# Down projections in pairs of token tiles, with a new interleaving of the steps

### Which function is being tuned?

```python
x = x + gelu(x @ mlp_w1 + mlp_b1) @ mlp_w2 + mlp_b2
xm = _ln(x, ln2_g, ln2_b)
...
for e in range(NEXP):
    he = gelu(xm @ exp_w1[e] + exp_b1[e])
    oe = he @ exp_w2[e] + exp_b2[e]
    moe_out = moe_out + comb[..., e:e + 1] * oe
return x + moe_out
```

### Which lines change?

A down step now computes two tiles of tokens, one behind the other, into columns 0 to 191 and 192 to 383 of DB, and VectorE reads both behind the second. For the dense MLP one addition covers both tiles; for the experts two instructions, one a tile, as the weights of the mix differ. A group has ten down steps in place of twenty, and all four orders of steps are new (those of ScalarE and GpSimd are left out here). On TensorE the sequence from the peaks of the second attention on is now: peak 0, up, up, peak 1, up, less 0, peak 2, up, less 1, peak 3, less 2, down, less 3, prob 0, down, prob 1 and so on, to pv 3, down, ctx 3, back, down, out. Before it was: peak 0, down, peak 1, down, less 0, peak 2, down, less 1, peak 3, up, less 2, down, less 3, prob 0, down, up, prob 1 and so on, to down, pv 3, down, ctx 3, down, back, down, out. In the first attention TensorE now goes from v 1 over the turn of the feed-forward's norm to peak 0 and then to the first expert's up projections; before, three of these and the gate stood ahead of peak 0. Peak 3 of the first attention now has one up projection and less 1 between it and peak 2, and had less 1 and a down projection.

```diff
+PAIR = 2
...
@@ -57,8 +58,9 @@
 def down_steps():
     steps = []
     for b in range(NB):
-        for t in range(T):
-            steps += [("down", b, t)] + ([("sum", 0, t)] if b == 1 else []) + ([("total", 0, t)] if b == NB - 1 else [])
+        for i in range(T // PAIR):
+            steps += [("down", b, i)]
+            steps += [(what, 0, PAIR * i + t) for what, block in (("sum", 1), ("total", NB - 1)) if b == block for t in range(PAIR)]
     return steps
 
 
...
-DVE_ORDER = "AUAAUDDUUDADUUUUAAUAAUUAUUUAUUUAAAUADADAUADUAAUAUADUAAAUADADUAAADAAADADAAAAADAAUAUUAUDADAAUDUAAADAAAADAAAAADAADAUDDDUADUUADDDAUAA"
+DVE_ORDER = "UUUAAADUUUADUAUAAAAUUUUAUAAUAAAAAAAUUAAUUAAAADAAADUDUDAAAADUAAUDADAUAAAUUAADAAAUAAUAUADAAAAAUAUAUUAADAUAAADDDADDAAUADUU"
-PE_ORDER = "UUUUUUADDAUAADDAAAAUUAUUUUUAUUUAAUUAADAAUUADADUDAADAAAUDAAAUADAUAUAUADADUAADAUAAAAUAAUUADADAADAAUADAADUAAUAAADAAAUADADDDADADDDAAA"
+PE_ORDER = "UUAUAUUUDAAUDAAUAAAUAUUAUUUUUAAUAAAUUAADAAUAAAUAADDAUADAUAUDAUAAUAUADDAUAAAAAADAUUAUAAUAAADAADAAUAAAUAAAUAUADDADADDAADA"
...
@@ -757,20 +759,23 @@
 
             def feed_forward(g, step, b, i):
                 if step == "down":
-                    d = T * b + i
-                    dve.wait_ge(dn_done, count(dn_done, g, d + 1))
+                    d = T * b + PAIR * i
+                    dve.wait_ge(dn_done, count(dn_done, g, d + PAIR))
                     if b == 0:
                         dve.wait_ge(handoff, count(handoff, g, 1))
-                        dve.tensor_tensor(out=xf[:, i, :], in0=DB[:, 0:E], in1=xf[:, i, :],
-                                          op=ALU.add).then_inc(dn_out, 1)
+                        mine = xf[:, PAIR * i:PAIR * (i + 1), :]
+                        dve.tensor_tensor(out=mine, in0=DB[:, 0:PAIR * E].rearrange("p (t n) -> p t n", t=PAIR), in1=mine,
+                                          op=ALU.add).then_inc(dn_out, PAIR)
                     else:
                         dve.wait_ge(acc_init, count(acc_init, g, 1))
                         dve.wait_ge(comb_ready, count(comb_ready, g, 1))
-                        if any_yet(dn_out, g, d + 1 - T):
-                            dve.wait_ge(dn_out, count(dn_out, g, d + 1 - T))
-                        dve.scalar_tensor_tensor(out=xf[:, i, :], in0=DB[:, 0:E],
-                                                 scalar=comb[:, i, b - 1:b], in1=xf[:, i, :],
-                                                 op0=ALU.mult, op1=ALU.add).then_inc(dn_out, 1)
+                        for h in range(PAIR):
+                            t = PAIR * i + h
+                            if any_yet(dn_out, g, d + h + 1 - T):
+                                dve.wait_ge(dn_out, count(dn_out, g, d + h + 1 - T))
+                            dve.scalar_tensor_tensor(out=xf[:, t, :], in0=DB[:, h * E:(h + 1) * E],
+                                                     scalar=comb[:, t, b - 1:b], in1=xf[:, t, :],
+                                                     op0=ALU.mult, op1=ALU.add).then_inc(dn_out, 1)
                 elif step == "stats":
                     dve.wait_ge(dn_out, count(dn_out, g, T))
                     statistics(g, xf, f_bn, f_bn_ready, f_mv, f_stats_ready, 1)
@@ -1022,20 +1027,21 @@
                         mm = pe.matmul(dst[:, 0:NEXP], fa[3][:, tok], wgate.tail[:, :], start=False, stop=True)
                     mm.then_inc(gate_done, 1)
                 elif step == "down":
-                    d = T * b + i
+                    d = T * b + PAIR * i
                     if isinstance(g, int) and g == 0 and d == 0:
                         pe.wait_ge(w2_in, 16 * NB)
                     if d == T:
                         pe.wait_ge(lg_ready, count(lg_ready, g, 1))
                     elif any_yet(dn_out, g, d):
                         pe.wait_ge(dn_out, count(dn_out, g, d))
-                    dst, tok = DB[:, 0:E], slice(i * P, (i + 1) * P)
-                    for m in range(MH):
-                        if i == 0:
-                            pe.wait_ge(gelu_done, count(gelu_done, g, MH * b + m + 1))
-                        mm = pe.matmul(dst, hid[:, b % 2, m, tok], w2[b][:, m, :], start=(m == 0),
-                                       stop=(m == MH - 1))
-                    mm.then_inc(dn_done, 1)
+                    for h in range(PAIR):
+                        t = PAIR * i + h
+                        for m in range(MH):
+                            if t == 0:
+                                pe.wait_ge(gelu_done, count(gelu_done, g, MH * b + m + 1))
+                            mm = pe.matmul(DB[:, h * E:(h + 1) * E], hid[:, b % 2, m, t * P:(t + 1) * P], w2[b][:, m, :],
+                                           start=(m == 0), stop=(m == MH - 1))
+                        mm.then_inc(dn_done, 1)
                 elif step == "turn":
                     pe.wait_ge(n3_ready, count(n3_ready, g, 1))
                     pe.wait_ge(gelu_done, count(gelu_done, g, MH))
```

More of the change, by code:

```diff
@@ L68 @@
 AHEAD = 0
-PE_ORDER = "UUUUUUADDAUAADDAAAAUUAUUUUUAUUUAAUUAADAAUUADADUDAADAAAUDAAAUADAUAUAUADADUAADAUAAAAUAAUUADADAADAAUADAADUAAUAAADAAAUADADDDADADDDAAA"
-ACT_ORDER = "UUAAAUUUDDUUDAADDUAUAUDAUDAUAUDUDAUAAAUAUAUDADUDUUAADDAAADAUUDADAUADUAAAAUAUAAADAAUAAUAAAUUAAAUAAAAAUDADADADDUADAADAAAAAUUAADDAAA"
-DVE_ORDER = "AUAAUDDUUDADUUUUAAUAAUUAUUUAUUUAAAUADADAUADUAAUAUADUAAAUADADUAAADAAADADAAAAADAAUAUUAUDADAAUDUAAADAAAADAAAAADAADAUDDDUADUUADDDAUAA"
-POOL_ORDER = "AUUUAADADUAAAAADAAUADAUAUDAAAUAAADAADADUDAADADUAUADUAADDADAAAAUUUDUUUUUADDDAUAAAAAADDUAAUUAAADAUAADUAAAADAAADAUUAUDAAAUUUUDUUAAUD"
+PE_ORDER = "UUAUAUUUDAAUDAAUAAAUAUUAUUUUUAAUAAAUUAADAAUAAAUAADDAUADAUAUDAUAAUAUADDAUAAAAAADAUUAUAAUAAADAADAAUAAAUAAAUAUADDADADDAADA"
+ACT_ORDER = "DAUAAUUUDUUAUAAUAAUAADUAUAUDUUUDAUAAUUDDAAUAAAAAUAAAAAUADAUUAAAUUAUADAUAAUAADUADUAAAAUAAADAAUADAADAAUUAADAUUAAADAAAADDA"
+DVE_ORDER = "UUUAAADUUUADUAUAAAAUUUUAUAAUAAAAAAAUUAAUUAAAADAAADUDUDAAAADUAAUDADAUAAAUUAADAAAUAAUAUADAAAAAUAUAUUAADAUAAADDDADDAAUADUU"
+POOL_ORDER = "ADDUDUAAAUAUUAAUUDAAAAAAADAUUDUDAUUDAAAAAAAUAUADAAAUAUAUUDAUUADADUADUADAUDUAAAUAAAAAUAAUADUDAAAUUAAAADAUAAUAAAUUAAUAAUA"
 assert all(o.count("A") == len(ATT) and o.count("U") == len(UPS) and o.count("D") == len(DOWNS)
```

### Where does the old version spend its time?

One profiled execution on the slowest core, in us unless ns is written; L12 is line 12 of the kernel. 1 busy time (PEld: TensorE's weight loads), 2 busy tenths in 40 slices (PEclk: granted clock), 3 DMA queues, 4 the chain that ended last, 5 costly groups with the idle time before them and its releaser, 6 DMA issues.

```text
span 4293.3 us, 89457 instructions
## 1 busy us (share of the span) xinstructions
PE 4126.5 (96%) x37620; PEld 3508.5 (82%) x37620; DVE 2063.8 (48%) x4784; ACT 1965.3 (46%) x2522; POOL 964.0 (22%) x887
## 2 busy tenths in 40 slices
PE   4799999999999999999999999999999999999998
PEld 4688888888888888888888888888888888888887
DVE  4445545445445445445445445445445455445451
ACT  1245444444454444454444444444444444444442
POOL 1121222122222122222122222122222122221211
PEclk8699999999999999999999999999999999999999
DMA  3000000000000000000000000000000000000000
GB/s 92 5 9 2 9 9 9 8 9 1 9 9 9 9 9 1 9 9 9 9 8 2 9 9 9 9 7 3 9 9 9 9 5 5 9 9 9 9 3 6
DMA packets 40367, 40.33 MB, mean 9 GB/s; under 512 B 12064, under 2 KB 36512, under 8 KB 39968
## 3 DMA queue, kind: packets, MB, share of 16 engines
q1 hardware_dynamic: 33824, 22.03, 1.9%
q0 software_dynamic: 6144, 12.59, 1.1%
HBM read 22.02 MB, written 12.58 MB: 8 GB/s over the span
## 4 chain that ended last, share of the span: by engine, by line
PE 76%; issue 10%; POOL 6%; DVE 5%; DMA 2%; SPq 0%; ACT 0%; POOLq 0%; DVEq 0%; ACTq 0%
PE db L1036 24%; PE att L965 5%; PE att L943 5%; PE u L868 5%; PE ob L977 5%; PE u L869 4%; PE u L875 4%; PE u L872 4%; PE u L878 4%; DMA emb<-in_table,idx 2%; PE ob L983 2%; POOL emb L434 2%; POOL r L465 1%; PE att L895 1%; PE ob L953 1%
## 5 line engine op out<-in xcount | busy, mean ns | idle before, releaser
L1036 PE MATMUL db<-w,hid 128*128 128x192 f32 x7680 | 1400.8, 332 | 41.7 <-DVE xf L764 33.0
L1036 PEld LDWEIGHTS db<-w,hid 128*128 128x128 f32 x7680 | 1238.1, 190 | 127.5 <-DVE xf L764 52.2
L565 ACT ACTIVATE hid<-u,b 128x512 f32<-128x512 f32 x960 | 646.4, 689 | 906.4 <-PE u L878 622.3
L708 DVE TENSOR_REDUCE top<-att 128x12 f32<-128x1536 f32 x256 | 450.0, 1758 | 238.6 <-PE att L943 230.2
L540 ACT ACTIVATE prob<-att 128x1536 f32<-128x1536 f32 x256 | 371.5, 1451 | 352.2 <-PE att L965 351.2
L868 PE MATMUL u<-fa,w_both 128*128 128x512 f32 x960 | 438.0, 456 | 11.7 <-ACT fa L555 10.2
L502 POOL TENSOR_TENSOR xf<-xf,eb 128x192 f32<-128x192 f32 x128 | 75.6, 591 | 1413.3 <-DVE xf L771 1413.3
L771 DVE SCALAR_TENSOR_TENSOR xf<-db,comb,xf 128x192 f32<-128x192 f32 x512 | 211.2, 413 | 368.7 <-PE db L1036 368.4
L872 PE MATMUL u<-fa,w_both 128*128 128x512 f32 x960 | 383.2, 399 | 0.0
L878 PE MATMUL u<-fa,w_tail 128*128 128x512 f32 x960 | 382.7, 399 | 0.0
L869 PE MATMUL u<-fa,w_both 128*128 128x512 f32 x960 | 381.0, 397 | 0.0
(11 more groups left out here) (187 smaller groups left out, 6562.3 us busy)
## 6 DMA issues: line engine op xcount, KB each, us to landing
out<-xf SPq DMA_DIRECT2D x128, 96.0 KB, 1.6
w<-in_exp_w SPq DMA_DIRECT2D x4, 576.0 KB, 9.7
emb<-in_table,idx POOLq DMA_INDIRECT x128
hid<-in_exp_w SPq DMA_DIRECT2D x4, 384.0 KB, 4.3
hid<-in_exp_w SPq DMA_DIRECT2D x8, 192.0 KB, 4.0
w<-in_mlp_w SPq DMA_DIRECT2D x1, 576.0 KB, 7.6
idx<-in_ids SPq DMA_DIRECT2D x32, 2.0 KB, 1.6
hid<-in_qk_w SPq DMA_DIRECT2D x2, 192.0 KB, 5.4
```

The lines of the kernel that those rows point to most:

```text
L565: act.activation(hid[:, b % 2, i, :], U[u % 2][:, :], ACT.Gelu, bias=b1[:, b, i:i + 1]).then_inc(gelu_done, 1)
L708: dve.tensor_reduce(top[:, i % 2, :].rearrange("p (j r) -> p j r", j=J)[:, :, D:D + C], A[:, :, 0:CW].rearrange("p j (c n) -> p j c n", c= ...
L1036: mm = pe.matmul(dst, hid[:, b % 2, m, tok], w2[b][:, m, :], start=(m == 0), stop=(m == MH - 1))
```

### What were the times without the change?

| | |
|---|---|
| time, median of 3 (lowest to highest) | 4286.69 us (4285.42 to 4287.87) |
| the profiled execution: its own time, its span | 4295.07 us, 4293.3 us |
| TensorE matmuls busy, weight loads busy | 4126.5 us (96%), 3508.5 us (82%) |
| VectorE, ScalarE, GpSimd busy | 2063.8 us (48%), 1965.3 us (46%), 964.0 us (22%) |
| TensorE busy in 128 us of the middle (2000 to 2128 us) | 125.33 us, granted clock 1.00 |
| TensorE idle ahead of a down projection, 330 to 4156 us | 35.6 us, of it 30.3 us ended by VectorE's line 764 |

### Faster or slower?

Change in run time: +0.4%.

The changed kernel takes 4302.86 us (4299.75 to 4308.69, median of six), the kernel before 4286.44 us: a ratio of 1.004, with a 95% interval of 1.0027 to 1.0053. The change makes the kernel slower by 0.4%.

The account below looks back on a forecast made before the run. TensorE, busy 125 of 128 us, was taken as the bound; 2.2 us removed and 2.7 us added made net +0.5 us a group, 31 groups, about +15 us, less about 2 us in the last: likeliest 4300 us, range 4245 to 4345.

Parts of the forecast that it names:

- The dense block's second downs: Dense block's downs, two and two: the second's 0.45 us wait for VectorE goes, two waits, 0.9 us a group gained.
- Ten seams: Places on TensorE where kinds of matmul change: estimated at 0.11 us each, 1.1 us a group gained with fewer down insertions.
- The wait ahead of the norm's turn: Norm's turn on TensorE: its wait of about 0.25 us was to go, with both v steps ahead of it.
- Three peaks a group with only an up and a transpose ahead of them: Next peak waits for the 1.76 us reduction behind a 1.26 us up and short transpose: some 0.4 us, 1.2 us in all.
- "Back" right behind "ctx": "Back" directly after "ctx", where work needing its product formerly started 1.30 us later without a wait: up to 0.9 us added.
- The wait of peak 0 behind the norm's turn: Peak 0 waits while VectorE does two shuffles and two v additions behind the norm: estimated 0.6 us a group added.
- The last group: Last group, which has no attention to cover its downs: gives back about 2 us.
- gains 2.2 forecast: Sum per group of what the change removes: dense downs' waits, ten seams and the wait at the norm's turn, 2.2 us.
- costs 2.7: Sum per group of the added waits: three peaks, "back" and peak 0, 2.7 us.
- Its way to the other side: VectorE reaches v additions earlier and seams cost 0.2 us: each group gains about 1.0 us, 4255 us; faster given 0.38.

### Why was the prediction right, and where its terms missed?

The prediction was 4300 us, slower, and the kernel takes 4302.86 us, against 4286.44 us before. The main cause of the outcome: every group of four sequences gained about 2.6 us of TensorE's time at the down projections and what stands around them, and lost about 3.1 us to waits of attention steps for VectorE that the down projections, now ten and not twenty, no longer cover. These steps are three peaks a group, which wait for the reduction of the peak before; peak 0 of the first attention, which waits for the v additions; and "back", which waits for the last normalised context. The net is 0.53 us a group (129.32 to 129.85 us, mean of 27), 31 groups long. That the waits are the loss is shown by cutting the VectorE work they wait for: halving the peak's reduction and cutting two of the three shuffles ahead of the v additions from 512 to 64 columns took 6.5 us from the kernel before (4286.9 to 4280.4 us; its groups stayed at 129.1 us, the gain lies ahead of them) and 65.6 us from the changed one (4302.9 to 4237.2 us). Only the third of these waits, that of "back", was read from the trace alone; no run took it away.

Step by step, in us a group:

- The dense block's second downs, which waited for VectorE, were put at 0.9 us. They gave 1.34 us: the dense downs took 9.11 us and take 7.77 us. The forecast counted the idle time of 0.45 us that the timeline prints, twice; each of these pairs lost 0.6 to 0.7 us (4.62 and 4.49 us against 3.90 and 3.87 us from start to start), so 0.2 to 0.3 us a pair lies outside the printed idle time. With the dense downs alone paired, and every other step left where it was, the kernel took 4248.6 us, 38 us less than before.
- Ten seams, where one kind of matmul follows another, were put at 0.11 us each, 1.1 us. The experts' downs gave 0.45 us (32.37 us before, 31.92 us after) and the ups 0.19 us, 0.64 us together: this term was too large by almost half of what was put.
- The wait ahead of the norm's turn (the transposes of the normalised tokens) was put at 0.25 us. With the second v step in front of it, 0.40 us went.
- Three peaks a group with only an up and a transpose ahead of them were put at 0.4 us each, 1.2 us. The wait is 0.41 us in the timeline; from start to start the step grew from 0.20 to 0.68 us, about 1.4 us for the three. This is the best sized of the terms of a group, and it follows from two durations: the reduction's 1.76 us on VectorE less the up's 1.26 us on TensorE.
- "Back" right behind "ctx", waiting for VectorE's normalised context, was put at up to 0.9 us. The wait is 0.72 us, but the step in its place before already held a wait of 0.18 us for DB, so the net is about 0.5 us (0.44 us in the sum of all ctx steps).
- The wait of peak 0 behind the norm's turn was put at 0.6 us and called an estimate. It costs 1.05 us: norm, two shuffles at about 0.65 us and two v additions stand in a row on VectorE and end at 2152.01 us, where the turn's last transposes started at 2150.76 us. With two shuffles cut to 64 columns the step fell by 0.73 us, and with half of the columns of each down projection read, ahead of the norm, by 0.19 us. This term was short by 0.45 us, almost a half of what it is.
- The last group, without attention, was to give back 2 us: from its gate, the matmuls that score the experts, to the end it went from 73.6 to 71.8 us.

So the direction rests on terms that were each found, and the closeness of the total is luck, as errors cancel: gains 2.2 forecast against 2.6 us, costs 2.7 against 3.1 us. The net of 0.5 us is hardly larger than the error of 0.4 us in either sum, and the forecast gave "slower" a chance of only 0.46. Its way to the other side, earlier v additions and seams of 0.2 us, did not come: the v additions came later than forecast, and the experts' eight seams gave 0.06 us each. The rival that seemed likeliest behind the result, that reading two tiles at a time holds VectorE and makes it late, is not the main cause: pairing the dense downs alone was a gain of 0.9%, and reading half of the columns in the changed kernel left all three waits in place. That run was 2.8 us faster; its middle group was 0.30 us shorter, 9 us over 31 groups, and four more stretches of TensorE at half clock took some 6 us of it back.

The profiled spans differ by 11.0 us, less than the medians: 17.6 us more from the first gate to the last, 1.9 us less behind it and 4.7 us less ahead of the first one, where the trace of the kernel before has 88.7 us at half clock and that of the changed kernel 75.1 us.

### What carries over to other kernels?

Where one engine's queue is the limit, a piece of work that waits for nothing is worth two things: its own time, and the wait of others that it covers. Merging two such pieces saves the wait and the seam between them but leaves a hole in the order for each place that one of them filled; count the places that need a cover (here a reduction of 1.76 us behind each peak) before pieces are merged, and merge first those that already stand side by side, as the dense downs did (0.9% faster alone). A busy time that falls with the same work while the time rises says that waits have grown elsewhere, and the list of waits of both kernels side by side says where.

### What did the runs show of the hardware?

The clock of TensorE fell in the middle of busy work. In the changed kernel with the peak's reduction halved, 11 of 31 groups ran 3.4 us at a granted clock of 0.50 (1.2 of 2.4 GHz), and each lost about 1.5 us; with two shuffles cut to 64 columns it was 11, with both cuts 9, with half of the columns read 6, against two in the changed kernel and one in the kernel before. In the kernels with the new order, TensorE had gone ahead of each such stretch through the norm's turn, a peak of 32-row matmuls, an up, the gate's sixteen matmuls of 4 and 8 columns and at least the start of another peak; with the shuffles cut, the trace lists no wait in the last 5 us ahead of any of the 11. In the kernel before two ups stand behind the gate, and its one stretch came elsewhere, right behind a wait of 3.0 us at a dense down. In the timeline of the kernel with the reduction halved, at such a stretch:

```profile
1102.73 0.95 PE L948 MATMUL att<-k,q 32*128 32x128 f32 x24
...
1104.06 0.63 PE L874 MATMUL u<-fa,w_both 128*128 128x512 f32 x1
1104.48 0.63 PE L877 MATMUL u<-fa,w_both 128*128 128x512 f32 x1
...
1107.82 0.39 PE L874 MATMUL u<-fa,w_both 128*128 128x512 f32 x1
1108.05 0.39 PE L877 MATMUL u<-fa,w_both 128*128 128x512 f32 x1
```

An up's matmuls are 0.42 us apart in it (1104.06 to 1104.48) and 0.23 us behind it. Why the changed kernel itself, with the same order, has only two of them is open. The Trainium skill, "TensorE: Matmul & The Clock Gate", section "What's actually happening", names two states of the clock, 1.2 and 2.4 GHz, and calls the low one the default, from which activity releases the engine; the trace agrees as to the levels, 0.50 and 1.00. Here the low one came in where TensorE's last wait lay 5 us back (it ended at 1098.81 us, the stretch begins at 1103.80 us).
